# Newton-Schulz matrix square root on Trainium2: other factors for the quartics, another order on all five engines, other ways to transpose in the first steps

## The chip, the cores and the metric

The kernel runs on the 8 cores of one Trainium2 chip. Each core does an eighth of the work by itself, and nothing is exchanged. The metric is the device time of the slowest core, in microseconds (us); it is 370.17 us before the change (median of 3 runs, 369.79 to 370.18).

## The reference

The input is `(32, 32, 128, 128)` float32: 1024 matrices of 128x128, 128 of them on each core. Each pair of neighbouring matrices is normalized together to mean 0 and variance 1, then each matrix `A` goes through a Newton-Schulz iteration for its square root, and the result is added to the input:

```
normA = jnp.sqrt(jnp.sum(A2 * A2, axis=(1, 2)))
Y = A2 / normA[:, None, None]
Z = I
for _ in range(5):
    T = 0.5 * (3.0 * I - jnp.matmul(Z, Y))
    Y = jnp.matmul(Y, T)
    Z = jnp.matmul(T, Z)
sA = Y * jnp.sqrt(normA)[:, None, None]
out = x + sA
```

All iterates are polynomials of `A`, so they commute, and the kernel evaluates them with fewer products than the loop has.

## The kernel before

A core has 8 **steps** of 16 matrices, each step 4 **batches** of 4 matrices. A batch fills one bank of TensorE's accumulation memory (128 x 512 float32), and every evacuation by VectorE (DVE), ScalarE (ACT) or GpSimd (POOL) handles one batch. A "group" below is a product of all four batches of one step: 16 matrices, 32 matmul instructions in the trace, since a float32 product is carried out as two.

A step has ten groups. In their names, which the texts below use with the step's number in brackets: `aa` = A·A, giving P; `pp1` = P·P, giving Z; `y2t` = Z with A; `w2`, giving W; `ww` = W·W, giving P2; `pp2` = P2·P2, giving Q; `v` and `y4` from Q; `w4`, giving T; `y5`, the last product. A matmul takes the transpose of its left operand, so four operands of a step (A, P, W, P2) are needed both straight and transposed. They are transposed in one of two ways:
- **by TensorE**: four transposes by a matmul with the identity for each batch (`at`, `pn`, `wt`, `p2n`), then a copy from the bank;
- **by squares**: VectorE transposes all 32x32 squares in place (`transpose_blocks`, L745, into `blocks_a`, `blocks_p`, `blocks_w`), and then the squares (i,j) are brought to place (j,i). ScalarE copies those on the diagonal (L472, and L467 for P2, with four more), and the others are DMAs of 64 KB on SyncE's queue (`move_squares`, L287): 12 for A, P and W, 8 for P2. All four batches go together in one DMA, so the product that needs them waits for the last batch and the last square.

Before, `A_BY_PE, P_BY_PE, W_BY_PE = 2, 2, 1` and `P2_BY_PE = 2`: steps 0 and 1 transpose A, P and P2 by TensorE, step 0 also W, and all else goes by squares. In the last two steps VectorE takes over part of the squares of P2 and W (L799, L806).

Between the products the quartic polynomials are evaluated as `Z = P·P + h1` with `h1 = H1·(A + P1) + H_EYE`. P and W get P1 on the diagonal by GpSimd (`add_eye`, L345); ScalarE writes `h1` and `h2` (L437, L444), GpSimd adds the diagonal to them (L345 again), and VectorE adds `h` to the bank (L819, L830). The output `x + out_scale·y5` is computed by VectorE, one instruction for each matrix (L841).

Statistics of a step are taken three steps ahead: `bn_stats` over all 16 matrices, two small products with a matrix of ones (`mean_product`, `sq_product`, in bank 7) that sum over the partitions, and 20 small VectorE operations between and after them. `make_a` writes the scaled A, one batch by VectorE and three by ScalarE in a middle step.

The order of everything is written out by hand, engine by engine. TensorE's loop for step i has `ww(i)`, `pp1(i+1)`, `y2t(i+1)`, `w2(i+1)`, `aa(i+2)`, `pp2(i)`, `v(i)`, `y4(i)`, `w4(i)`, `y5(i)`. Banks are given by name: 0 to 3 (LOW) for some groups; 4, 5, 6, 4 (HIGH) for the others, where the fourth batch waits until the first is out of bank 4. SyncE's queue has, in each step, 8 moves for P2, 12 for W, 12 for P, 4 loads, 12 for A, 4 stores.

## Time and profile before

| | |
|---|---|
| time, median of 3 runs | 370.17 us (369.79 to 370.18) |
| span of the profiled execution (first to last instruction, slowest core) | 356.7 us |
| spans of the eight cores | 352.4 to 356.7 us |
| TensorE / VectorE / ScalarE / GpSimd busy | 90% / 81% / 64% / 43% of the span |
| moved by DMA | 34.16 MB in 46128 packets |

The record of the kernel before gives the profiled execution by its span; its whole time is not listed apart from the three runs, so the median of these, 13.5 us more than the span, stands beside it. "Busy" of TensorE includes time at a lower granted clock, and pieces of one instruction in a pipeline overlap, so a group of 32 that is shown as 3.74 us starts 3.57 us after the one before it.

### The profile page before, as it was taken

How to read it: one execution, taken by the hardware profiler on the slowest of the kernel's cores; microseconds unless marked ns; L12 is line 12 of the kernel's file. 1: busy time of each engine (PE TensorE's matmuls, PEld its weight loads, DVE VectorE, ACT ScalarE, POOL GpSimd, SP SyncE). 2: the span in 40 equal slices, each digit the busy share in tenths (PEclk: the TensorE clock that was granted, in tenths of full speed). 3: DMA queues.
4: the chain of work that ended last, by engine and by line, in shares of the span. 5: the costliest groups of instructions: out<-in, count | busy, mean ns of one | idle time of the engine just before them, and what ended most of it. 6: DMA issues, size and time to landing. Idle time of an engine off the chain costs nothing.

```text
span 356.7 us, 9268 instructions; the slowest of 8 cores (352.4 to 356.7 us)
## 1 busy us (share of the span) xinstructions
PE 322.2 (90%) x2738; PEld 316.0 (89%) x2738; DVE 289.5 (81%) x762; ACT 227.4 (64%) x435; POOL 154.0 (43%) x128
## 2 busy tenths in 40 slices
PE   0689989999999999799998999989989999799993
PEld 0579979999998999689988999889989999799993
DVE  4698889988998999788979899799938398969334
ACT  0176946898475994939687795959597807716220
POOL 0044475557356537280906464281908610504000
PEclk9999999999999999999999999999999999988886
DMA  6900000133516456733783366433383351102405
GB/s 178 268 27 1 3 0 2 40 77 96 148 45 168 104 141 160 168 81 88 195 181 76 82 169 154 115 84 81 86 184 76 96 128 30 32 2 65 84 0 119
DMA packets 46128, 34.16 MB, mean 96 GB/s; under 512 B 5120, under 2 KB 37888, under 8 KB 46080
## 3 DMA queue, kind: packets, MB, share of 16 engines
q1 hardware_dynamic: 46080, 33.57, 38.4%
q8 instruction: 23, 0.38, 0.5%
q14 instruction: 25, 0.20, 0.3%
HBM read 8.39 MB, written 8.39 MB: 47 GB/s over the span
## 4 chain that ended last, share of the span: by engine, by line
PE 52%; DVE 13%; SPq 12%; issue 12%; ACT 5%; DMA 3%; DVEq 0%; ACTq 0%
PE bank L1054 49%; SPq L287 10%; PE bank L1049 3%; DVE x_sb L841 3%; DMA x_sb<-x 2%; SPq L332 1%; ACT w_n L427 1%; ACT p_n L467 1%; ACT y_t L419 1%; DVE w_t L806 1%; DVE blocks_p L745 1%; DMA p_n<-blocks_p 1%; SPq L282 1%; DVE p_t L811 1%; DVE p_t L823 1%
## 5 line engine op out<-in xcount | busy, mean ns | idle before, releaser
L345 POOL TENSOR_TENSOR h<-h,eye_h 128x512 f32<-128x512 f32 x64 | 80.2, 1285 | 65.7 <-ACT h L444 59.5
L345 POOL TENSOR_TENSOR w_n<-w_n,eye_p 128x512 f32<-128x512 f32 x30 | 38.6, 1316 | 65.5 <-DVE blocks_w L745 65.5
L1054 PE MATMUL bank<-p_n,p_t 128*128 128x128 f32 x512 | 61.9, 278 | 3.0 <-DMA p_n<-blocks_p 2.5
L1054 PEld LDWEIGHTS bank<-p_n,p_t 128*128 128x128 f32 x512 | 59.6, 194 | 3.6 <-issue 3.4
L345 POOL TENSOR_TENSOR a_n<-a_n,eye_p 128x512 f32<-128x512 f32 x28 | 35.0, 1279 | 44.2 <-PE bank L1049 27.2
L834 DVE SCALAR_TENSOR_TENSOR p_t<-bank,eye 128x512 f32<-128x512 f32 x32 | 21.6, 682 | 19.4 <-PE bank L1054 19.0
L419 ACT ACTIVATE y_t<-bank 128x512 f32<-128x512 f32 x32 | 18.4, 592 | 27.8 <-PE bank L1054 27.5
L841 DVE SCALAR_TENSOR_TENSOR x_sb<-bank,out_scale,x_sb 128x128 f32<-128x128 f32 x128 | 34.3, 340 | 1.1 <-PE bank L1054 0.9
L1054 PE MATMUL bank<-zq_n,y_t 128*128 128x128 f32 x256 | 31.3, 277 | 3.2 <-ACT w_n L427 2.8
L1054 PE MATMUL bank<-a_t,a_n 128*128 128x128 f32 x256 | 31.9, 278 | 2.3 <-DVE p_t L811 1.0
L1054 PE MATMUL bank<-w_t,w_n 128*128 128x128 f32 x256 | 31.7, 284 | 2.4 <-DVE w_t L806 2.4
L411 ACT ACTIVATE a_n<-x_sb,a_bias,a_scale 128x128 f32<-128x128 f32 x76 | 31.3, 496 | 4.0 <-DVE a_bias L708 4.0
L1054 PEld LDWEIGHTS bank<-zq_n,y_t 128*128 128x128 f32 x256 | 29.7, 192 | 4.2 <-issue 4.2
L1054 PEld LDWEIGHTS bank<-w_t,w_n 128*128 128x128 f32 x256 | 30.9, 200 | 2.6 <-issue 2.6
L1054 PEld LDWEIGHTS bank<-a_t,a_n 128*128 128x128 f32 x256 | 29.7, 192 | 3.7 <-issue 3.7
L1054 PE MATMUL bank<-w_t,zq_n 128*128 128x128 f32 x256 | 31.8, 281 | 1.2 <-DVE zq_n L830 1.1
L745 DVE STREAM_TRANSPOSE blocks_p<-p_t 128x512 f32<-128x512 f32 x48 | 32.8, 689 | 0.0
L1054 PEld LDWEIGHTS bank<-w_t,zq_n 128*128 128x128 f32 x256 | 30.3, 196 | 1.9 <-issue 1.9
L1054 PE MATMUL bank<-p_t,y_t 128*128 128x128 f32 x256 | 31.4, 283 | 0.1
L745 DVE STREAM_TRANSPOSE blocks_w<-w_n 128x512 f32<-128x512 f32 x28 | 19.2, 699 | 14.7 <-ACT w_n L427 14.6
L1054 PE MATMUL bank<-y_t,zq_n 128*128 128x128 f32 x256 | 30.9, 280 | 0.1
L1054 PEld LDWEIGHTS bank<-p_t,y_t 128*128 128x128 f32 x256 | 30.6, 200 | 0.2 <-issue 0.2
(75 smaller groups left out, 592.1 us busy)
## 6 DMA issues: line engine op xcount, KB each, us to landing
x_sb<-x SPq DMA_DIRECT2D x32, 256.0 KB, 5.4
out<-x_sb SPq DMA_DIRECT2D x32, 256.0 KB, 3.9
p_n<-blocks_p SPq DMA_DIRECT2D x112, 64.0 KB, 2.0
w_t<-blocks_w SPq DMA_DIRECT2D x76, 64.0 KB, 2.0
a_t<-blocks_a SPq DMA_DIRECT2D x68, 64.0 KB, 2.0
```

The costliest lines, as they stand in the source:

```text
L282: sp.dma_start(x_sb[:, s % SLOTS, bs(b)], x_dram[s, :, bs(b)]).then_inc(x_loaded[s % SLOTS][b], 16)
L287: sp.dma_start(dst[j * SQUARE:(j + 1) * SQUARE, i], blocks[i * SQUARE:(i + 1) * SQUARE, j]).then_inc(moved, 16)
L332: sp.dma_start(out_dram[i, :, bs(b)], x_sb[:, i % SLOTS, bs(b)]).then_inc(out_stored[i % SLOTS], 16)
L345: return nc.gpsimd.tensor_tensor(tile[:, bs(b)], tile[:, bs(b)], on_batch(eye_multiple), ALU.add)
L411: ins = nc.scalar.activation(a_n[:, m], x_sb[:, s % SLOTS, m], ACT.Identity, scale=a_scale[:, s % 2, m:m + 1], bias=a_bias[:, s % 2, m:m + 1])
L419: nc.scalar.activation(y2_t[s % 2][:, bs(b)], bank[LOW[b]][:], ACT.Copy).then_inc(y2t_ready, 1)
L427: nc.scalar.activation(w_n[:, bs(b)], bank[banks[b]][:], ACT.Copy, scale=1.0 / Q_SCALE ** 2).then_inc(w_ready, 1)
L745: ins = nc.vector.transpose(batch_by_squares(blocks, b), of_banks(src[:, bs(b)]))
L834: nc.vector.scalar_tensor_tensor(t5_n(s)[:, bs(b)], bank[LOW[b]][:], -0.5 / Q_SCALE ** 2, on_batch(eye_15), ALU.mult, ALU.add).then_inc(t5 ...
L841: ins = nc.vector.scalar_tensor_tensor(x_sb[:, s % SLOTS, m], bank[HIGH[b]][:, i], out_scale[:, s % SLOTS, m:m + 1], x_sb[:, s % SLOTS, m] ...
L1049: ins = nc.tensor.transpose(bank[banks[b]][:, i], src[:, m], eye[:])
L1054: ins = nc.tensor.matmul(bank[banks[b]][:, i], lhs_t(m), rhs(m), start=True, stop=True)
```

## The change

- **Quartic with two shifts.** P is kept with one multiple of the identity added (P_T) where it is the left operand and another one (P_N) where it is the right. Their product then already holds the constant, so `h1`, `h2` and their additions go: VectorE computes `Z = H1·A + bank` in one instruction (and the same for Q with W).
- The diagonal squares of P and P2, which need the other shift, are now written by GpSimd (`diagonal`), not copied by ScalarE.
- **Last product.** ScalarE scales y5 out of the bank into `y2_t` (`y5_scaled`, 4 instructions a batch), and GpSimd adds it to x (`x_plus_y5`). Only the last step keeps VectorE's form.
- ScalarE makes all of A, apart from two batches of step 0. A and W have two buffers each.
- **Eight banks in turn.** All groups and small products take the next of the 8 banks (`turns`, `claim`); a turn waits until the one 8 turns earlier is evacuated.
- **Step 0 batch by batch.** Statistics and scales of step 0 run in three chains (batch 0, batch 1, batches 2 and 3), and step 0 goes through all its products, interleaved by batch, before `pp1(1)` starts.
- **Transposes.** By TensorE: all four operands in step 0, and P2 of the last step. All else, step 1 included, by squares; VectorE no longer moves squares at the end.
- Loads of x are issued for steps 0, 3, 1, 4, 2, and five steps are loaded ahead. The square root's table is loaded before the data is there (`warm`). The small operations are other ones (21 a chain), and the factors are computed otherwise.

```diff
-P1, P0 = -4.5, 3.375
-H1, H0 = -8.625, 24.609375
-H_EYE = H0 - H1 * P1
+P1 = -4.5
+H1 = -8.625
+P_SUM, P_PRODUCT = 6.75, 36.0 - H1 * P1
+P_T = (P_SUM + (P_SUM * P_SUM - 4.0 * P_PRODUCT) ** 0.5) / 2.0
+P_N = P_SUM - P_T
...
-        A_BY_PE, P_BY_PE, W_BY_PE = 2, 2, 1
...
+        BY_PE = dict(a={0}, p={0}, w={0}, p2={0, last})
...
+        DVE_MAKES = {0: (0, 2)}
...
+        FIRST_PARTS = [range(0, 1), range(1, 2), range(2, 4)]
...
+            load(0)
+            load(3)
+            load(1)
+            load(4)
+            load(2)
+            move_a(1)
+            move_p(1)
+            move_a(2)
+            for b in every:
+                store(0, b)
+            reload(5)
+            move_w(1)
+            move_p(2)
+            move_a(3)
+            move_p2(1)
+            move_w(2)
+            move_p(3)
+            move_a(4)
+            for i in range(2, last):
+                for b in every:
+                    store(i - 1, b)
+                move_p2(i)
+                if i + 4 <= last:
+                    reload(i + 4)
+                move_w(i + 1)
+                if i + 2 <= last:
+                    move_p(i + 2)
+                if i + 3 <= last:
+                    move_a(i + 3)
...
-            def h_plus_eye(s, tile, scaled, ready):
-                for b in range(BATCHES):
-                    pool.wait_ge(scaled, batch_done(s, b))
-                    add_eye(tile, b, eye_h).then_inc(ready, 1)
...
+            def diagonal(dst, i):
+                rows = slice(i * SQUARE, (i + 1) * SQUARE)
+                eyes = eye_pd[rows, rows].unsqueeze(1).broadcast_to([SQUARE, STEP_MATS, SQUARE])
+                return nc.gpsimd.tensor_tensor(dst[rows, i], blocks_p[rows, i], eyes, ALU.add)
...
+            def x_plus_y5(s, b):
+                pool.wait_ge(y5_ready, done(s, b))
+                nc.gpsimd.tensor_tensor(x_sb[:, s % SLOTS, bs(b)], x_sb[:, s % SLOTS, bs(b)], y2_t[s % 2][:, bs(b)],
+                                        ALU.add).then_inc(out_ready, 1)
...
+            def y5_scaled(s, b):
+                act.wait_ge(y5_ps, done(s, b))
+                act.wait_ge(*small_out_at(chain_of(s, b), OUT_SCALE_MADE))
+                for i, m in enumerate(mm(b)):
+                    ins = nc.scalar.activation(y2_t[s % 2][:, m], bank_of("y5", s, b)[:, i], ACT.Copy,
+                                               scale=out_scale[:, s % SLOTS, m:m + 1])
+                ins.then_inc(y5_ready, 1)
...
-                nc.vector.tensor_tensor(zq_n[:, bs(b)], bank[banks[b]][:], h1[:, bs(b)], ALU.add).then_inc(z_ready, 1)
+                nc.vector.scalar_tensor_tensor(zq_n[:, bs(b)], a_n[s % 2][:, bs(b)], H1, bank_of("pp1", s, b)[:],
+                                               ALU.mult, ALU.add).then_inc(z_ready, 1)
...
+            def claim(kind, s, b=0):
+                n = place[kind, s, b]
+                if n >= BANKS:
+                    pe.wait_ge(*evicted(*TURNS[n - BANKS]))
+                return bank[n % BANKS]
...
+            def ww(s, b):
+                into = claim("ww", s, b)
+                if by_pe("w", s):
+                    pe.wait_ge(wt_ready, pe_transposes_of("w", s, b))
+                elif b == 0:
+                    pe.wait_ge(w_copied, squares_of("w", s, len(DIAGONAL)))
+                    pe.wait_ge(wt_moved, squares_of("w", s, len(OFF_DIAGONAL) * MOVES))
+                pe.wait_ge(w_p1_ready, done(s, b))
+                products(into, b, lambda m: w_n[s % 2][:, m], lambda m: t_of(w_t[s % 2], m), ww_ps)
```

The tables of turns move TensorE's instructions. The first place is TensorE at the end of `w2(1)`, which is the product `zq_n,y2_t_1`. Before, from the second batch of `w2(1)` on (the rows after it are `pp2(0)`, the first `v(0)`):

```order
L1054 MATMUL bank5<-zq_n,y2_t_1 128x128 x4
L1054 MATMUL bank6<-zq_n,y2_t_1 128x128 x4
L1054 MATMUL bank4<-zq_n,y2_t_1 128x128 x4
L1054 MATMUL bank0<-p2_n,p2_t 128x128 x4
L1054 MATMUL bank1<-p2_n,p2_t 128x128 x4
L1054 MATMUL bank2<-p2_n,p2_t 128x128 x4
L1054 MATMUL bank3<-p2_n,p2_t 128x128 x4
L1035 MATMUL bank7<-mean_sum,mean_w 128x8
L1054 MATMUL bank0<-w_t_0,zq_n 128x128 x4
```

Now, from the second-last batch of `w2(1)` on, and with `ww(1)` (`w_t_1,w_n_1`), which needs the squares of W:

```order
L1369 MATMUL bank2<-zq_n,y2_t_1 128x128 x4
L1369 MATMUL bank3<-a_t_1,zq_n 128x128 x4
L1369 MATMUL bank4<-a_t_0,a_n_0 128x128 x4
L1369 MATMUL bank5<-a_t_0,a_n_0 128x128 x4
L1369 MATMUL bank6<-zq_n,y2_t_1 128x128 x4
L1369 MATMUL bank7<-a_t_0,a_n_0 128x128 x4
L1369 MATMUL bank0<-w_t_1,w_n_1 128x128 x4
L1369 MATMUL bank1<-w_t_1,w_n_1 128x128 x4
L1369 MATMUL bank2<-w_t_1,w_n_1 128x128 x4
L1369 MATMUL bank3<-w_t_1,w_n_1 128x128 x4
L1369 MATMUL bank4<-p_n,p_t 128x128 x4
```

The five groups `pp2(0)`, `v(0)`, `y4(0)`, `w4(0)`, `y5(0)` stood between `w2(1)` and `ww(1)`; now one batch of `aa(2)` does, as step 0 is finished earlier.

The second place is SyncE's queue, its first entries. Before:

```order
L282 DMA x_sb<-x 128x4x128 x16
L287 DMA a_t_0<-blocks_a 32x512 x8
L287 DMA w_t_1<-blocks_w 32x512 x12
L287 DMA p_n<-blocks_p 32x512 x12
L282 DMA x_sb<-x 128x4x128 x4
L287 DMA a_t_1<-blocks_a 32x512 x12
L332 DMA out<-x_sb 128x4x128 x4
L287 DMA w_t_0<-blocks_w 32x512 x12
```

Now:

```order
L331 DMA x_sb<-x 128x4x128 x20
L343 DMA a_t_1<-blocks_a 32x512 x12
L343 DMA p_n<-blocks_p 32x512 x12
L343 DMA a_t_0<-blocks_a 32x512 x12
L339 DMA out<-x_sb 128x4x128 x4
L331 DMA x_sb<-x 128x4x128 x4
L343 DMA w_t_1<-blocks_w 32x512 x12
L343 DMA p_n<-blocks_p 32x512 x12
L343 DMA a_t_1<-blocks_a 32x512 x12
```

The moves for A and P of step 1 are new, and W of step 1 now stands behind four sets of DMAs that belong to the steps around it.

## Rows read from the trace of the kernel before

**Rows 1.** The page: span of the slowest core.
```profile
span 356.7 us, 9268 instructions; the slowest of 8 cores (352.4 to 356.7 us)
```
**Rows 2.** TensorE's timeline: start us, us, engine, line, operation, out<-in, count [idle before].
```profile
19.10 0.63 PE L1049 MATMUL bank<-eye,a_n 128*128 128x128 f32 x4 [1.90 <-DVE a_n L732]
...
129.46 3.74 PE L1054 MATMUL bank<-w_t,w_n 128*128 128x128 f32 x32
...
210.49 3.74 PE L1054 MATMUL bank<-w_t,w_n 128*128 128x128 f32 x32
...
224.77 1.13 PE L1054 MATMUL bank<-zq_n,y_t 128*128 128x128 f32 x8 [0.58 <-ACT w_n L427]
...
232.95 0.37 PE L1039 MATMUL bank<-sq_row,sum_w 128*128 128x16 f32 x2 [0.82 <-DVE sq_row L660]
...
287.67 3.74 PE L1054 MATMUL bank<-w_t,w_n 128*128 128x128 f32 x32
...
312.43 5.37 PE L1054 MATMUL bank<-w_t,w_n 128*128 128x128 f32 x32 [2.44 <-DVE w_t L806]
...
346.43 4.44 PE L1054 MATMUL bank<-p_t,y_t 128*128 128x128 f32 x32
```
**Rows 3.** VectorE's timeline, start of the program.
```profile
17.86 1.10 DVE L732 TENSOR_SCALAR a_n<-x_sb,mean,a_scale 128x128 f32<-128x128 f32 x4
```
**Rows 4.** ScalarE's timeline, start of the program.
```profile
14.32 1.28 ACT L395 ACT_TABLE_LOAD   x1 [14.32 <-DVE roots_sq L688]
```
**Rows 5.** The page: GB/s that the DMA engines moved, 40 equal slices.
```profile
GB/s 178 268 27 1 3 0 2 40 77 96 148 45 168 104 141 160 168 81 88 195 181 76 82 169 154 115 84 81 86 184 76 96 128 30 32 2 65 84 0 119
```
**Rows 6.** One handover: a product group on TensorE, its first eviction on VectorE.
```profile
75.00 3.74 PE L1054 MATMUL bank<-a_t,a_n 128*128 128x128 f32 x32
...
76.17 0.69 DVE L811 TENSOR_TENSOR p_t<-bank,eye_p 128x512 f32<-128x512 f32 x1 [0.71 <-PE bank L1054]
```
**Rows 7.** Groups by line: shapes xcount | busy us, mean ns of one | idle before.
```profile
L841 DVE SCALAR_TENSOR_TENSOR x_sb<-bank,out_scale,x_sb 128x128 f32<-128x128 f32 x128 | 34.3, 340 | 1.1 <-PE bank L1054 0.9
L745 DVE STREAM_TRANSPOSE blocks_p<-p_t 128x512 f32<-128x512 f32 x48 | 32.8, 689 | 0.0
...
L411 ACT ACTIVATE a_n<-x_sb,a_bias,a_scale 128x128 f32<-128x128 f32 x76 | 31.3, 496 | 4.0 <-DVE a_bias L708 4.0
...
L811 DVE TENSOR_TENSOR p_t<-bank,eye_p 128x512 f32<-128x512 f32 x32 | 21.6, 678 | 2.0 <-PE bank L1054 1.8
...
L437 ACT ACTIVATE h<-a_n 128x512 f32<-128x512 f32 x32 | 17.9, 633 | 0.1
```
**Rows 8.** Line 345, GpSimd's additions: duration ns min/median/max, first and last start.
```profile
L345 POOL TENSOR_TENSOR a_n<-a_n,eye_p x28: 1262/1277/1314, 19.9 to 256.5; 128x512 f32<-128x512 f32 x28
```
**Rows 9.** Line 287, the moves of squares: SyncE's time to issue one, time to landing.
```profile
L287 SPq DMA_DIRECT2D w_t<-blocks_w x76: 507/591/1790, 74.6 to 306.8; - x76
...
DMA to landing us min/median/max: 1.9/2.0/4.0
```
**Rows 10.** SyncE's queue: start us, us from first issue to end of the last, count.
```profile
199.48 7.47 SPq L287 DMA_DIRECT2D p_n<-blocks_p  x12
...
210.54 8.46 SPq L287 DMA_DIRECT2D a_t<-blocks_a  x12
219.10 2.48 SPq L332 DMA_DIRECT2D out<-x_sb  x4
```
**Rows 11.** Span and mean granted TensorE clock of two cores.
```profile
core 0: 356.7 us, clock 0.975
...
core 5: 352.4 us, clock 0.998
```
**Rows 12.** Windows: us, busy us (x) of PE, PEld, DVE, ACT, POOL; PEclk, DMA share, GB/s.
```profile
170.90:210.50 39.60, 37.54 (x327) 36.74 (x326) 35.68 (x93) 30.04 (x59) 19.79 (x17) 1.00 0.54 131
...
312.40:351.00 38.60, 38.37 (x288) 38.03 (x288) 23.57 (x56) 11.87 (x20) 4.96 (x4) 0.83 0.18 42
```
**Rows 13.** Line 681, a small VectorE operation: duration ns min/median/max.
```profile
L681 DVE TENSOR_SCALAR var_eps<-group_sq x8: 163/590/1205, 13.2 to 235.9; 128x8 f32<-128x8 f32 x8
```

More of the change, by code:

```diff
@@ L256, in bs, with bank_of @@
+        TURNS = turns(last, first_chains)
+        place = {turn: n for n, turn in enumerate(TURNS)}
+        assert len(place) == len(TURNS)
+        def bank_of(kind, s, b=0):
+            return bank[place[kind, s, b] % BANKS]
         def bs(b):
@@ L333, in _ @@
+            for b in every:
+                store(last, b)
             for slot in range(SLOTS):
@@ L1197, in _ @@
[L1197 to L1212 removed]
+            keep_warm(8)
@@ new lines, in _ @@
+            aa(0, 0)
+            at(0, 1)
+            pn(0, 0)
+            aa(0, 1)
+            pp1(0, 0)
+            pn(0, 1)
+            at(0, 2)
+            y2t(0, 0)
+            mean_product(3)
+            pp1(0, 1)
+            at(0, 3)
+            aa(0, 2)
+            y2t(0, 1)
+            aa(0, 3)
+            sq_product(3)
+            for b in range(2):
+                w2(0, b)
+            pn(0, 2)
+            wt(0, 0)
+            pn(0, 3)
+            wt(0, 1)
+            for b in range(2, 4):
+                pp1(0, b)
@@ new lines, in _ @@
+            ww(0, 0)
+            y2t(0, 2)
+            ww(0, 1)
+            mean_product(4)
+            y2t(0, 3)
+            p2n(0, 0)
+            w2(0, 2)
+            p2n(0, 1)
+            pp2(0, 0)
+            wt(0, 2)
+            pp2(0, 1)
+            w2(0, 3)
+            for b in range(2):
+                y4(0, b)
+            wt(0, 3)
+            ww(0, 2)
+            for b in range(2):
+                v(0, b)
+            ww(0, 3)
+            sq_product(4)
+            p2n(0, 2)
@@ new lines, in _ @@
+            w4(0, 0)
+            p2n(0, 3)
+            pp2(0, 2)
+            w4(0, 1)
+            pp2(0, 3)
+            aa(1, 0)
+            for b in range(2, 4):
+                y4(0, b)
+            aa(1, 1)
+            mean_product(5)
+            for b in range(2, 4):
+                aa(1, b)
+            for b in range(2, 4):
+                v(0, b)
+            y5(0, 0)
+            w4(0, 2)
+            y5(0, 1)
+            w4(0, 3)
+            y5(0, 2)
+            sq_product(5)
@@ new lines, in _ @@
+            y5(0, 3)
+            for b in range(2):
+                pp1(1, b)
+            y2t(1, 0)
+            pp1(1, 2)
+            y2t(1, 1)
+            w2(1, 0)
+            y2t(1, 2)
+            w2(1, 1)
+            pp1(1, 3)
+            aa(2, 0)
+            w2(1, 2)
+            y2t(1, 3)
+            for b in range(1, 3):
+                aa(2, b)
+            w2(1, 3)
+            aa(2, 3)
+            for b in every:
+                ww(1, b)
+            for b in every:
+                pp1(2, b)
@@ new lines, in _ @@
+            for b in every:
+                y2t(2, b)
+            mean_product(6)
+            for b in every:
+                w2(2, b)
+            for b in range(2):
+                aa(3, b)
+            sq_product(6)
+            for b in range(2, 4):
+                aa(3, b)
+            for b in every:
+                pp2(1, b)
+            for b in every:
+                v(1, b)
+            for b in every:
+                y4(1, b)
+            for b in every:
+                w4(1, b)
@@ new lines, in _ @@
+            for b in range(3):
+                ww(last, b)
+            for b in range(2):
+                p2n(last, b)
+            ww(last, 3)
+            p2n(last, 2)
+            pp2(last, 0)
+            p2n(last, 3)
+            for b in range(1, 4):
+                pp2(last, b)
+            for b in every:
+                v(last, b)
+            for b in every:
+                y4(last, b)
+            for b in every:
+                w4(last, b)
+            for b in every:
+                y5(last, b)
```

1939 lines of the change are left out of this document (1074 added, 865 removed), and 21 rows, old and new, of the table order.

## The prediction

> **What bounds the kernel now.** I read the page first, then TensorE's timeline (start against start), then the queue of SyncE, then windows. The span is 356.7 us [rows 1]; the median time is 370.17, so 13.5 us lie around the span, which I keep. TensorE is the bound: a group starts 3.57 us after the one before it where nothing waits (its 3.74 us overlap), so 80 groups are 286 us. What matters is where it loses time:
> - Start: the first transpose of A is at 19.10 [rows 2], as the scaled A exists only from 17.86 on [rows 3]; a table load of 1.28 us lies ahead of it [rows 4].
> - Middle steps: `ww(2)` starts at 129.46, `ww(4)` at 210.49, `ww(6)` at 287.67 [rows 2], so a step takes 40.5 and then 38.6 us, against 10 groups and two small products, 35.7 + 0.35 = 36.1 (one is shown with 0.37, part of it overlap). The loss is in small waits: the fourth batch of `w2` for its bank (0.58), `sq_product` for its sum (0.82) [rows 2].
> - End: `ww(7)` waits 2.44 us for its last squares; it then takes 5.37 us and the last group 4.44 us for the same 32 instructions [rows 2]. In this window the granted clock is 0.83 of the upper level, 2.4 GHz, against 1.00 before [rows 12]. Another core had clock 0.998 throughout and was 4.3 us shorter [rows 11].
>
> **The change part by part.**
>
> *Other engines, a middle step.* VectorE loses the 16 output instructions (4.2 us) and one batch of A (1.1), from 35.7 busy [rows 12] to some 30.5. The new Z and Q also read one bank and one tile, so I price them like P, 0.68 [rows 7]. ScalarE loses 8 multiples at 0.55 and 8 squares at about 0.63 (9.4), and gains 16 scalings of y5, priced like the making of A (4 in 1.65, so 6.6), and a batch of A: 30.0 [rows 12] becomes 28.9. GpSimd loses 8 additions, gains 8 diagonals (512 elements a partition, as an addition has) and 4 additions to x, all at 1.24 each back to back: 19.8 becomes 24.8 [rows 8, 12]. All three stay under 36.1, so I cost them at nothing there; cover gone, each would set the step by its own sum. Two waits are added: the copy of `y2t(i+1)` waits for x + y5 of step i-1. ScalarE then has all its copies queued behind that. y5 leaves at 1.65 us a batch and GpSimd follows by 1.3, so the last addition ends 6.7 us after `ww(i)` starts; the copies are due at 8.2, and nothing is lost.
>
> *Start, -5.1.* Batch 0 has its own statistics, and the table is loaded early. VectorE then stands before `statistics(1,0)`, whose x is the ninth load. At the rates of [rows 5] (1.59 MB in the first 8.9 us, then 268 GB/s) 2.36 MB are in at 11.8. Two scales and A (1.1) later the first transpose is at 14.0 instead of 19.10. Bounds: 13.0 and 17.
>
> *Step 0 and `aa(1)`.* 11 groups (39.3), 64 transposes (7.0) and small products (1.6) are 47.9 us of TensorE. First one batch, then two, are in flight, and a product, its eviction and the next product take 2.1 us: product 0.89 and start of eviction 1.17 after its start [rows 6], eviction 0.68 [rows 7], handover 0.2. Going through the orders of the first 16 us, I fill 12.3 of 16.5, then lose 1.4 more: 5.6 in all (bounds 0 and 14; nearest to the fully fed 60 to 130 us would be 0, but VectorE has some 45 us of work in these 46, by my estimate: 40 evictions and transposes 25, statistics of three steps 10, small ones 10). Step 0 ends at 67.5, and `aa(1)` at 60.2, eight batch turns earlier.
>
> *Three holes in steps 1 and 2.* These follow from the squares. 12 moves take 7.5 us to issue, sometimes 8.5 [rows 10], and the last lands 2.0 (1.9 to 4.0) after its issue [rows 9]: 8.9 us from first issue to last landing, bounds 8.0 and 12.
> - `pp1(1)`: after `aa(1)` come P (0.9) and the transposes still queued on VectorE (2.6), then 8.9: 72.6. TensorE is free at 67.5: hole 5.1.
> - `ww(1)`: from 72.6, sixteen batch turns with small waits, 14.7, to 87.3. `w2(1)` ends at 86.4; copy and transpose 1.6; SyncE has just issued the load of step 5 (after `move_a(2)` and the stores), 0.7; 8.9 to land: 97.6. Between stands one batch of `aa(2)`. Hole 10.3. Before, five groups of step 0 covered this (17.9 us).
> - `pp1(2)`: its moves are queued behind those of W, 7.5 later, 105.2. `ww(1)` ends at 103.0 with a half clock spell (below). Hole 2.2.
> - A short idle before `ww(7)` made that group 1.6 us longer [rows 2]; I put 1.7 for each of the first two holes, one of them contained above.
> Then nine groups and 0.4 to `ww(2)`: 105.2 + 32.6 + 1.7 = 139.5, against 129.46: **+10.0**, with the earlier start in it.
>
> *From `ww(2)` on.* Eight banks in turn take the small waits away: a turn waits for the eviction eight turns back, long done. The next limit is SyncE: 44 moves and 8 large DMAs a step. At 0.62 us each that is 32.4, at the 8.46 for 12 of [rows 10] it is 36.7. And there is a loop: `pp2(i)` starts at T; `v`, `y4`, three batches of A, the last transpose of A end at T + 17.3; 12 moves (8.5), stores (2.5) [rows 10], 8 moves of P2 and landing (7.5) make T + 35.9, when `pp2(i+1)` is due at 36.1. So I take 36.4 a step, bounds 36.1 and 39. Four steps are 145.6, step 6 without `aa` 32.5, the last step 6 groups, 16 transposes and 1.5 of handovers, 24.7: 202.8, so TensorE ends at 342.3. Before, it went from 129.46 to 350.87: 221.4. **-18.6**, of which 12 in the steps, 6 at the end, nearly all of that the clock. Behind the last product stay 5.9 us (350.87 to 356.7), the same code.
>
> *Clock of the slowest core.* The 4.3 us between [rows 11] were clock. I keep 2 for it.
>
> Sum: 356.7 + 10.0 - 18.6 + 2 = 350.1, rounded up by 0.4 for waits not seen; with 13.5 around it **364.0 us**.
>
> TensorE's clock is the one place where a rule speaks against the gain. The rows show 1.00 in the densest middle step and 0.83 at the end [rows 12]. The Trainium skill (TensorE: Matmul & The Clock Gate, Part 1) says that a peak-current limit takes a die to 13/16 of the clock while its cores all run dense matmuls, and holds it. Held for all 80 groups, the sum would be some 50 us more by that rule; the middle steps of this trace do not agree, the end does.
>
> **The rivals.** A change within 0.2% (369.4 to 370.9) is about what a measurement cannot tell from none.
> - *VectorE clogs step 0 (slower).* Its queue is in order and holds about 100 small operations of five chains between the evictions. In the trace such an operation takes 0.16 to 1.2 us, median 0.59 [rows 13], and the long ones lie under an addition of GpSimd. If a quarter of them cost 0.8 more, VectorE has 20 us more, of which half reach TensorE: `aa(1)` at 70 instead of 60.2, time 374. It turns slower where `aa(1)` ends after 66.6. For it: 45 us of work in 46. Against: few additions of GpSimd run so early. The Trainium skill (GPSIMD Engine Reference, 1. Specifications) has the two engines share their SBUF interfaces where VectorE reads two SBUF inputs or runs in its two-port mode.
> - *SyncE bounds the middle steps.* If moves cost 0.75 (12 took up to 8.8 elsewhere; median 0.59 [rows 9]) and P2 lands late, a step takes 38.5: four times 2.1, time 372.4. Against: the loop closes at 35.9 with the slow figure for A.
> - *The lower clock spreads.* The denser product stream brings the clock of the end for long stretches: 3.57 becomes 4.27 (4.44 less the overlap of 0.17), and over 200 us that is +39: 403. For it: the end on core 0. Against: 1.00 in a middle step at 37.5 of 39.6 us busy [rows 12].
> - *The holes are smaller.* If step 0 fills nearly at once and squares land in 8.0 us, 5.6 + 3 go, and the clock stays full: 353.
> - *No gain, as the holes cancel it.* Two more us in each hole and a late start (17): 370.
>
> **How the numbers follow.** Forecast 0.60, clogged start 0.14, SyncE 0.07, clock 0.03, smaller holes 0.11, cancelled 0.05. Faster than 369.4: the forecast and smaller holes, and of the rest 0.04: 0.75. Within 0.2%: 0.05. Slower: 0.20. The range takes in the bounds that are likely together: start and step 0 -5 and +8, holes ±3, steps ±4, clock -2 and +3; it reaches from 354 to 374, which leaves out half of the smaller holes, half of the clogged start, and the clock.
>
> **What would show it.** Right: a first transpose near 14; idle of about 5 us before `pp1(1)` and 10 before `ww(1)`, released by DMA; `ww(2)` near 139; steps of 36 to 37 us from there; no wait before `ww(7)`; TensorE's end near 342. Wrong: a hole before `ww(1)` under 5 us or over 15; `aa(1)` ending after 66; steps over 38 with waits for DMA of P2; a granted clock near 0.8 in the middle steps.

## The result and the profile after

The change makes the kernel slower: 380.34 us (median of 4 runs, 378.91 to 381.8) against 370.12 us (4 runs, one more than the 370.17 above was taken from), a ratio of 1.0276 (95% interval 1.0247 to 1.0304). The forecast was 364.0 with a range to 374.

The page of the changed kernel, span, TensorE's busy time and the granted clock in 40 slices (9 is 90% or more of 2.4 GHz):

```profile
span 380.3 us, 9396 instructions; the slowest of 8 cores (374.3 to 380.3 us)
...
PE 347.3 (91%) x2722; PEld 343.3 (90%) x2722; DVE 265.9 (70%) x648; ACT 208.2 (55%) x480; POOL 180.9 (48%) x150
...
PEclk9659999969758989898898989889898898988999
```

The clock row is where before and after differ most: before it was 9 in all but the last five slices, now it is 6 and 5 in the second and third, and goes up and down from the ninth on. All eight cores had a mean clock of 0.873 to 0.906, against 0.975 and 0.998 in [rows 11]. The whole time of this profiled execution was 381.8 us, only 1.5 us over its span.

TensorE's timeline after (columns as in [rows 2]):

```profile
15.32 1.08 PE L1364 MATMUL bank<-eye,a_n 128*128 128x128 f32 x4 [2.38 <-DVE a_n L857]
...
17.96 2.04 PE L1369 MATMUL bank<-a_t,a_n 128*128 128x128 f32 x8 [0.99 <-POOL a_n L414]
...
65.29 1.13 PE L1369 MATMUL bank<-a_t,a_n 128*128 128x128 f32 x8 [0.60 <-DVE p_t L947]
...
73.39 1.13 PE L1369 MATMUL bank<-p_t,y_t 128*128 128x128 f32 x8 [0.59 <-DVE p_t L947]
78.87 3.75 PE L1369 MATMUL bank<-p_n,p_t 128*128 128x128 f32 x16 [4.35 <-DMA p_n<-blocks_p]
...
107.08 6.29 PE L1369 MATMUL bank<-w_t,w_n 128*128 128x128 f32 x32 [9.75 <-DMA w_t<-blocks_w]
115.72 5.43 PE L1369 MATMUL bank<-p_n,p_t 128*128 128x128 f32 x32 [2.35 <-DMA p_n<-blocks_p]
...
152.99 4.44 PE L1369 MATMUL bank<-w_t,w_n 128*128 128x128 f32 x32
...
193.59 3.76 PE L1369 MATMUL bank<-w_t,w_n 128*128 128x128 f32 x32
...
234.71 3.74 PE L1369 MATMUL bank<-w_t,w_n 128*128 128x128 f32 x32
```

Three things are to be seen. The holes stand where they were forecast, before `pp1(1)`, `ww(1)` and `pp1(2)`, released by the DMAs of squares, with 4.35, 9.75 and 2.35 us (5.1, 10.3 and 2.2 in the prediction). The first transposes take 1.08 us where before they took 0.63 [rows 2]: the start of step 0 runs at half clock. And behind `ww(2)` groups of 32 take 4.44 us in one place and 3.74 in the next, with no wait between them; steps are 40.6 and 41.1 us long, not 36.4. The windows (columns as in [rows 12]) show why:

```profile
17.90:27.00 9.10, 8.56 (x38) 7.85 (x39) 7.40 (x27) 1.42 (x4) 1.27 (x1) 0.50 0.65 171
...
129.00:144.00 15.00, 15.00 (x115) 15.00 (x114) 11.92 (x26) 7.16 (x15) 9.25 (x8) 0.82 0.34 83
144.30:149.50 5.20, 5.20 (x49) 5.20 (x48) 3.15 (x6) 5.20 (x14) 2.13 (x3) 1.00 0.28 68
193.60:234.70 41.10, 41.10 (x326) 41.10 (x325) 31.54 (x73) 27.54 (x65) 25.15 (x21) 0.86 0.50 123
```

In a middle step TensorE is busy for all of 41.10 us (37.5 of 39.6 before [rows 12]); VectorE has 31.5 (forecast 30.5), ScalarE 27.5 (28.9), GpSimd 25.2 (24.8). The other engines are where the sum had them. TensorE waits for nobody: it is slow by its clock, 0.86 in this step.

### The profile page after: what moved, and what is told of

It reads as the page before. It is cut to its first block, busy times and chain, and to the rows that moved or that the text cites. A ratio compares the mean times of both kernels' runs of the same rounds, so it can differ in the third digit from the quotient of the medians.

```text
span 380.3 us, 9396 instructions; the slowest of 8 cores (374.3 to 380.3 us)
## 1 busy us (share of the span) xinstructions
PE 347.3 (91%) x2722; PEld 343.3 (90%) x2722; DVE 265.9 (70%) x648; ACT 208.2 (55%) x480; POOL 180.9 (48%) x150
## 4 chain that ended last, share of the span: by engine, by line
PE 77%; SPq 9%; DVE 4%; issue 3%; DMA 3%; ACT 1%; POOL 1%; DVEq 0%; ACTq 0%; POOLq 0%
PE bank L1369 75%; SPq L343 8%; SPq L331 2%; PE bank L1364 2%; DMA x_sb<-x 1%; DMA p_n<-blocks_p 1%; DVE x_sb L954 1%; ACT a_n L534 1%; POOL a_n L414 1%; DVE blocks_p L862 1%; DMA a_t<-blocks_a 1%; DVE blocks_a L862 0%; DVE stats L756 0%; DVE a_n L857 0%; DVE fourth_u L842 0%
## 5 line engine op out<-in xcount | busy, mean ns | idle before, releaser
L427 POOL TENSOR_TENSOR p_n<-blocks_p,eye_pd 32x512 f32<-32x512 f32 x52 | 65.8, 1266 | 79.5 <-DVE blocks_p L862 73.7
L1369 PE MATMUL bank<-p_n,p_t 128*128 128x128 f32 x512 | 70.5, 301 | 6.7 <-DMA p_n<-blocks_p 6.7
L534 ACT ACTIVATE a_n<-x_sb,a_bias,a_scale 128x128 f32<-128x128 f32 x120 | 48.3, 484 | 11.3 <-DVE a_bias L814 8.4
L414 POOL TENSOR_TENSOR w_n<-w_n,eye_p 128x512 f32<-128x512 f32 x32 | 39.9, 1272 | 22.5 <-DVE blocks_w L862 17.9
L447 POOL TENSOR_TENSOR x_sb<-x_sb,y_t 128x512 f32<-128x512 f32 x28 | 34.7, 1273 | 19.8 <-ACT y_t L575 19.8
L925 DVE TENSOR_TENSOR p_t<-bank,eye_pt 128x512 f32<-128x512 f32 x32 | 21.6, 683 | 28.2 <-PE bank L1369 28.1
L1369 PE MATMUL bank<-a_t,a_n 128*128 128x128 f32 x256 | 36.9, 302 | 2.9 <-POOL a_n L414 1.4
L563 ACT ACTIVATE v_t<-bank 128x512 f32<-128x512 f32 x32 | 19.1, 596 | 36.2 <-PE bank L1369 36.1
L575 ACT ACTIVATE y_t<-bank,out_scale 128x128 f32<-128x128 f32 x112 | 29.8, 377 | 9.8 <-PE bank L1369 9.8
L1369 PE MATMUL bank<-a_t,zq_n 128*128 128x128 f32 x256 | 34.8, 296 | 0.0
L1369 PEld LDWEIGHTS bank<-a_t,zq_n 128*128 128x128 f32 x256 | 33.2, 211 | 0.3 <-issue 0.2
L1369 PE MATMUL bank<-zq_n,v_t 128*128 128x128 f32 x256 | 33.2, 291 | 0.0
```

What stands on the lines that cost most here:

```text
L414: return nc.gpsimd.tensor_tensor(tile[:, bs(b)], tile[:, bs(b)], on_batch(eye_p1), ALU.add)
L427: return nc.gpsimd.tensor_tensor(dst[rows, i], blocks_p[rows, i], eyes, ALU.add)
L447: nc.gpsimd.tensor_tensor(x_sb[:, s % SLOTS, bs(b)], x_sb[:, s % SLOTS, bs(b)], y2_t[s % 2][:, bs(b)], ALU.add).then_inc(out_ready, 1)
L534: ins = nc.scalar.activation(a_n[s % 2][:, m], x_sb[:, s % SLOTS, m], ACT.Identity, scale=a_scale[:, s % 2, m:m + 1], bias=a_bias[:, s % 2 ...
L563: nc.scalar.activation(v_t[:, bs(b)], bank_of("v", s, b)[:], ACT.Copy).then_inc(v_ready, 1)
L575: ins = nc.scalar.activation(y2_t[s % 2][:, m], bank_of("y5", s, b)[:, i], ACT.Copy, scale=out_scale[:, s % SLOTS, m:m + 1])
```

## The experiments

Below, "low" is a pair of cores (0 and 1, 2 and 3, and so on) whose mean granted clock in one execution was under 0.93; the two cores of a pair were always on the same side of that bound. "Pairs" counts pairs over all executions of a kernel. "At full clock" is short for an execution or a pair that is not low; half clock at the start and behind a hole is still in it. The experiments came in five sets. Each set ran on one chip, with the kernel before in it; the third and the fifth were on the same chip, the others on chips of their own.

### First set: is it the clock, and what are the holes worth?

`e1_after_zero` and `e2_before_zero` scale A by 0 in the changed kernel and in the one before, so their outputs are x plus nothing.

```diff
-nc.vector.reciprocal(a_scale[:, s % 2, ms], norm[:, ms]).then_inc(small, 1)
+nc.vector.tensor_tensor(a_scale[:, s % 2, ms], norm[:, ms], norm[:, ms], ALU.subtract).then_inc(small, 1)
```

> The changed kernel with the scale of A made zero, so that A is zero and every product works on zeros and multiples of the identity; the output is then not the reference's. Every instruction, wait and byte is as before. Theory 1, the granted clock depends on the current that the operands draw: the clock stays at 1.00 from the second group of ww(1) on, a group costs 3.57 us, and the 75 or so groups and the last step, which now cost about 0.5 us more each on average, give back 25 to 30 us: 351 to 355 us. Rival, the clock follows how busy TensorE is and not what it multiplies: clock 0.88 and 380 us again.

> The kernel before with A made zero in the same way (output not the reference's). The profiled execution of before had a span of 356.7 us with clock 0.975, but its runs take 370.2 us, and those of the changed kernel lie only 1.5 us over their spans. Theory 1 (the timed executions of before are held at a lower clock too, and the profiled one was not): zeros give 353 to 356 us, 1.5 us over a span of about 352.4. Rival (13.5 us lie around the span of before whatever the clock): 366 to 370 us. If both zero kernels are at full clock, their difference is what the change is worth without the clock: by the two timelines 0 to 4 us for the change.

Measured: 363.07 us (362.04 to 364.86) and 355.63 (354.84 to 356.36), beside 371.04 for the kernel before with its data. No pair was low (0 of 16 in each). For the kernel before that is to be held against 10 of 28 with its data on the same chip: the 0.81 clock goes with the data, and without it this kernel is some 15 us faster. For the changed kernel it is weaker, as the unaltered one was not in this set (its variants `e4_fill` and `e3_gap4` had 8 and 2 of 20 pairs low), and `e11_no_warm` below has 0 of 24 with full data. The result pointed at my base: its 370.12 held a low clock that its profiled execution did not show.

`e3_gap4` lets the first batch of `v`, `y4`, `y5` and `pp1` wait, from step 2 on, until the batch just before is evacuated; `e4_fill` puts dummy transposes (36, 88, 18) into the three holes.

```diff
                 if n >= BANKS:
                     pe.wait_ge(*evicted(*TURNS[n - BANKS]))
+                if kind in ('v', 'y4', 'y5', 'pp1') and s >= 2 and b == 0:
+                    pe.wait_ge(*evicted(*TURNS[n - 1]))
```

```diff
+            def dummies(into, times):
+                for _ in range(times):
+                    nc.tensor.transpose(into[:, 0], eye[:], eye[:])
...
                 into = claim("pp1", s, b)
+                if b == 0 and s in (1, 2):
+                    dummies(into, {1: 36, 2: 18}[s])
...
                 into = claim("ww", s, b)
+                if b == 0 and s == 1:
+                    dummies(into, 88)
```

> The changed kernel with four added waits a step from step 2 on: before the first batch of v, y4, y5 and pp1, TensorE waits until the batch just before is evacuated, about 1 us of idle each. Theory 2, it is the gapless stream that brings the lower clock, as the kernel before with 3.5 us of waits a step had 1.00: the clock rises to 0.95 or more, a step is 40 us as now, and the time is 376 to 381 us, hardly changed. If the clock does not depend on such gaps, steps become 44 to 45 us and the time 400 us.

> The changed kernel with dummy transposes of the identity (36, 88 and 18) in the holes before pp1(1), ww(1) and pp1(2), where TensorE now waits for moves of squares; they go to the bank that the group is about to write. Theory 1 or 2: only the half clock behind the holes goes, 1.7 to 2 us each for two or three, so 3 to 6 us less, and the 0.81 spells in the middle steps stay: 374 to 377 us. Rival, theory 3, the fall to idle and the sudden load after it set off the lower clock: without holes the middle steps have 1.00 and the time is 350 to 356 us.

Measured: 395.55 us (394.53 to 412.76) and 378.05 (360.4 to 381.35). The gaps were far dearer than I had put them: a step takes 44.1 us, 5.4 of them without a matmul, and the granted clock in it is 0.96 on the slowest core, so there is some half clock too. How the rest divides was not measured. Even so 2 of 20 pairs were low: gaps of this kind do not rule the 0.81 clock out, and whether they make it rarer can't be said without the unaltered kernel on this chip. With the holes filled 8 of 20 pairs were low, with a median span of 376.6; the others had 357.1. The low clock was now a matter of some pairs, not of all.

### Second set: does the start decide?

At the start the changed kernel has short idles between its dummies. `e5_warm` has more dummies there, `e6_fill_warm` these and the ones in the holes, `e7_fill_warm_zero` both with A scaled by 0; `e8_before_hole` is the kernel before with one idle of 10 us.

```diff
-            keep_warm(5)
+            keep_warm(14)
             mean_product(1)
...
-            keep_warm(8)
+            keep_warm(16)
             sq_product(1)
             mean_product(2)
-            keep_warm(8)
+            keep_warm(28)
```

```diff
+                if i == 0:
+                    for k in range(8):
+                        pool.wait_ge(idle_done, k) if k else None
+                        nc.gpsimd.tensor_tensor(idle[:], on_batch(eye_h)[:, 0:3], on_batch(eye_h)[:, 0:3], ALU.add).then_inc(idle_done, 1)
...
+                if i == 1:
+                    pe.wait_ge(idle_done, 8)
                 if 1 <= i < last:
                     w_w(i)
```

> The changed kernel with more dummy transposes at the start (14, 16 and 28 in place of 5, 8 and 8), so that TensorE does not idle for 1.0 to 2.4 us there. Theory A (the half clock between 8 and 27 us comes from the short idles before the first transpose): the four transposes of batch 0 take 0.6 instead of 1.08 us, the early products run at 1.07 instead of 2.04 us for 8 instructions, step 0 ends 3 to 5 us earlier, and the time falls from 380 to 375 to 377, as the 0.81 clock of the middle is untouched. Theory B (TensorE waits there for VectorE anyway): the clock is full, and the end of step 0 moves by less than 1 us; 379 to 381.

> The same start and dummy transposes in the three holes (36 before pp1(1), 88 before ww(1), 18 before pp1(2)). Theory A (idle on all eight cores brings the clock down twice: half clock behind the hole, 0.81 in spells on all cores later): spans of the undisturbed cores 348 to 352, and the median of the runs 370 to 378, since some pairs of cores still have 0.81 as in the kernel before. Rival (0.81 comes from dense work, whatever stands before it): all cores 370 to 378 in every run.

> As the last one, with A scaled by 0, so that every product is of matrices that are zero or a multiple of the identity (the output is x plus nothing). Here the clock of 0.81 should not occur. Theory A: 350 to 354 us, against 363.1 for the changed kernel with zero data and holes and 355.6 for the kernel before with zero data: the order of the change is then worth 2 to 5 us at a full clock. Rival (the rest of the half clock and the idle itself are the loss): 357 to 361.

> The kernel before, with one idle of some 10 us put in front of ww(1) at 89.6 us: GpSimd does eight small additions on a tile of its own, which TensorE waits for. Nothing else changes. Theory A (a hole on all cores is what starts the spells of 0.81): 371 plus 10 of idle, 2 to 3 of half clock, and spells of 0.81 on all eight cores behind it: 385 to 395, all cores within 1% of each other. Rival (the hole costs itself and its half clock only): undisturbed cores 364 to 368, median 381 to 384, and the pairs of cores as unlike each other as in the kernel before.

Measured: 358.29 (1 of 16 pairs low), 357.39 (2 of 20), 362.30 (0 of 16) and 382.07 us (11 of 24), beside 370.86 for the kernel before (24 of 28). `e5_warm` looked like a full proof that the start decides, 22 us from some dummies. `e8` spoke against the idle as a trigger: the other pairs kept 0.973 to 0.985 behind the hole and had a span of 365.4 us, 12.9 more than without it, so a hole costs itself and a little half clock, and low pairs were no more frequent with it. Two of its six executions went further, 395.76 and 404.08 us, with pairs at 0.81 to 0.86 in the mean; the first set had one such execution of the unaltered kernel before (392.57 us, a pair at 0.82). `e7` missed, 5 us slower than `e6`. Most of that was lost before `ww(2)`, which starts 5.9 us later in core 0 (149.54 against 143.63), in part by half clock at the start (2.05 us for eight instructions that take 1.13 in `e6`). The subtraction that makes the zeros also takes longer in the mean than the reciprocal it replaces, and lies in the chain that `make_a` waits for; how much of the 5 us is its doing was not measured. Groups by line, first of `e6`, then of `e7`:

```profile
L811 DVE RECIPROCAL a_scale<-norm 128x16 f32<-128x16 f32 (+2 forms) x10 | 2.2, 217 | 0.1
```

```profile
L811 DVE TENSOR_TENSOR a_scale<-norm 128x16 f32<-128x16 f32 (+2 forms) x10 | 6.0, 596 | 0.1
```

The zero runs say something about the clock of 0.81; as a price of the change at full clock they are no use, since the edit differs between the kernels.

`e6` shows what binds a changed kernel at full clock with no holes. TensorE's waits of its slowest core:

```profile
PE bank L1369 <- DMA p_n<-blocks_p: 7.8, 7, 1.7
PE bank L1472 <- POOL eye L409: 2.0, 1, 2.0
```

Seven waits for squares of P or P2. In core 0 `ww(2)` starts at 143.63, against 144.5 to 150.5, mostly 147, in the cores of the unaltered kernel at full clock (below), but the next three steps take 36.6, 37.9 and 37.5 us. That is the rival "SyncE bounds the middle steps", at half its size, and it takes back most of what the holes give: spans of 353.8 where `e5_warm`, holes and all, has 354.9.

### Third set: the same kernel once more

No edit in `e9_after_again`; `e10_warm_again` is `e5_warm`; `e11_no_warm` has no dummies at the start at all.

> The changed kernel once more, unaltered, since it was timed beside none of the experiments. Theory A (its start, at half clock from 8 to 27 us, decides whether the clock of 0.81 comes later; the start with more dummy transposes gave 358.3): 378 to 382, with 0.81 on all cores again. Rival (which cores get 0.81 depends on the chip and the occasion, not on the start): about 362 to 364 on this chip in most runs, i.e. what the product with zero data gave, or as often disturbed as the kernel with the longer start.

> The changed kernel with more dummy transposes at the start, as in the run that gave 358.3, once more beside the unaltered one. Theory A: 356 to 360, some 20 less than the unaltered one on the same chip. Rival (chip and occasion): within 6 us of the unaltered one, the 4 to 5 us of half clock at the start being all there is.

> The changed kernel without any dummy transpose at the start: TensorE then does only the small products of the statistics before the first transpose. Theory A (the start decides): as bad as the unaltered one or worse, 378 to 386, with 0.81 on all cores. Rival (chip and occasion): 0 to 3 us more than the unaltered one, for a start at half clock until 27 us or later.

Measured: 358.38 (2 of 24 pairs low), 356.39 (2 of 28) and 356.11 us (0 of 24), beside 370.58 (20 of 44). Theory A, that the start decides, fell: the unaltered kernel, 380.3 at first, took 358.4 here. Between the executions without a low pair the longer start makes a difference of 1.3 us (medians 357.7 and 356.4), but these executions overlap (356.5 to 358.6 and 355.2 to 358.0); without dummies all six are at 355.9 to 356.4. Nor does the longer start remove the half clock on every core. TensorE's timeline of core 6 of `e10`, the longest:

```profile
16.27 0.63 PE L1364 MATMUL bank<-eye,a_n 128*128 128x128 f32 x4 [1.35 <-DVE a_n L857]
...
22.11 2.05 PE L1369 MATMUL bank<-a_t,a_n 128*128 128x128 f32 x8 [0.38 <-POOL a_n L414]
```

TensorE's timeline of the unaltered kernel at full clock:

```profile
17.01 1.09 PE L1364 MATMUL bank<-eye,a_n 128*128 128x128 f32 x4 [3.84 <-DVE a_n L857]
...
80.38 3.75 PE L1369 MATMUL bank<-p_n,p_t 128*128 128x128 f32 x16 [4.73 <-DMA p_n<-blocks_p]
...
107.74 6.52 PE L1369 MATMUL bank<-w_t,w_n 128*128 128x128 f32 x32 [10.10 <-DMA w_t<-blocks_w]
116.16 5.44 PE L1369 MATMUL bank<-p_n,p_t 128*128 128x128 f32 x32 [1.90 <-DMA p_n<-blocks_p]
...
150.47 3.74 PE L1369 MATMUL bank<-w_t,w_n 128*128 128x128 f32 x32
...
186.94 3.74 PE L1369 MATMUL bank<-w_t,w_n 128*128 128x128 f32 x32
...
223.85 3.74 PE L1369 MATMUL bank<-w_t,w_n 128*128 128x128 f32 x32
...
260.27 3.74 PE L1369 MATMUL bank<-w_t,w_n 128*128 128x128 f32 x32
```

Steps of 36.5, 36.9 and 36.4 us: the forecast's 36.4, once the clock is granted.

### Fourth set: chance, chip or program?

`e12_before_no_warm` is the kernel before without `keep_warm(28)` and `keep_warm(6)`; `e13_no_warm_again` is `e11_no_warm`; `e14_no_warm_fill` adds the dummies in the holes to it; `e15_after_third` is unaltered.

> The kernel before without its 34 dummy transposes ahead of and between the first transposes of A. So far the clock of 0.81 came to 20 of 44 pairs of cores of the kernel before, and to 0 of 24 of the changed kernel without dummies. Theory C (the dense burst of dummies on all cores at the start is what leads to 0.81 later): no pair of cores below 0.95 in any run, 355 to 359 (352 to 355 plus 1 to 3 for a start at half clock). Rival D (0.81 comes by chance and chip; 0 of 24 was luck, or belongs to the changed kernel): as often as in the kernel before on the same chip, median 370 to 374.

> The changed kernel without its dummy transposes, once more. Theory C: again no pair at 0.81, 355.8 to 356.5. Rival D: in some of the runs a pair at 0.89 to 0.90 and 376 to 380 us.

> The changed kernel without dummies at the start, but with dummies in its three holes in step 1 and 2, so that the half clock behind them (6 to 10 us, twice) goes. From windows at half clock I expect 3 to 4 us less than without them: 352 to 353. Theory C in its narrow form (only the start matters) has no pair at 0.81 here either; if any burst of dummies does it, pairs at 0.89 come back from about 90 us on.

> The changed kernel unaltered, a third time, as the base on this chip. 356.5 to 358.6 in runs without 0.81, some 380 in those with it; by theory C 1 in 6 pairs or so are disturbed, by rival D as often as the other kernels of this call.

Measured: 354.25, 378.37, 377.23 and 378.69 us, beside 356.29. On this chip the kernel before was low in 1 of 52 pairs, and without dummies in none of 36. But 4 of its 9 executions had a pair at 0.954 and took 362.2 to 363.6: a lower clock for a shorter time, which the bound of 0.93 does not count. Every form of the changed kernel was low nearly everywhere: 19 of 20, 19 of 20 and 20 of 20 pairs. Theory C, that the dummies bring it, fell as well. With those four left out, `e12` against the kernel before has a ratio of 0.9942 (0.9924 to 0.996): a difference of 0.6%, and the only variant that beats the kernel before on its own chip with both at full clock.

`e14` has its holes filled and hardly any half clock behind them, only 0.81. Windows of it; the clock fell at about 90 us on all eight cores and came back at 251 to 253:

```profile
130.00:170.00 40.00, 40.00 (x302) 40.00 (x301) 25.15 (x50) 25.11 (x60) 23.21 (x19) 0.81 0.39 100
...
252.00:292.00 40.00, 40.00 (x360) 40.00 (x359) 32.67 (x61) 30.77 (x70) 27.46 (x23) 1.00 0.41 103
```

302 matmuls in 40 us against 360: at this clock TensorE, with nothing to wait for, does 0.84 of its full work, and a group starts 4.27 us after the one before it, not 3.57. Yet it is only 1.5 us faster than the unaltered kernel beside it: dummies in a hole don't shorten the wait for the squares, they only save the half clock behind it (`ww(2)` at 153.67 against 155.40 us, core 0 of each).

### Fifth set: the depth of the banks, and the kernel before with a low pair

`e16_four_deep` undoes one part of the change, `e17_before_look` is the kernel before for its own profile, `e18_after_fourth` the changed one as a base.

```diff
                 if n >= BANKS:
                     pe.wait_ge(*evicted(*TURNS[n - BANKS]))
+                if kind not in ("mean", "sq") and s >= 1:
+                    k = n - 4
+                    while TURNS[k][0] in ("mean", "sq"):
+                        k -= 1
+                    pe.wait_ge(*evicted(*TURNS[k]))
```

> The changed kernel, where from step 1 on a turn waits for the eviction four turns back as well as for the one eight turns back: the depth of eight banks is undone, and all else stays. Theory (0.81 hits what is dense): if the chip gives 0.81 to the unaltered kernel on all cores, this one pays less for it, as it loses 0.3 to 1 us a group in waits anyway; 378 to 388 there, with 0.81 on fewer pairs if density matters. Where the clock is full: 362 to 380. Rival (the depth was worth nothing): within 1 us of the unaltered one.

> The kernel before, unaltered, for its own profiles with a disturbed pair of cores. I expect one spell of 0.81 of 150 to 160 us on such a pair, which costs it 16 us (352.5 to 368.5), where the same spell costs a core of the changed kernel 22 to 23; its start at 40 to 60 us from the start of the span, in step 0. Rival: several short spells, or one that starts near 90 us as in the changed kernel.

> The changed kernel, unaltered, as the base on this chip. Either 356.5 to 358.6 (no 0.81), or 377 to 380 (0.81 from 90 us on for 150 to 160 us on at least one pair); nothing between them.

Measured: 360.09 (0 of 24 pairs low), 370.90 (39 of 56) and 379.43 us (7 of 24; 356.79 and 357.87 in the two executions without a low pair), beside 370.57 (45 of 68). At full clock the depth of eight is worth 360.1 - 357.3 = 2.8 us, from six executions against two: a middle step takes 37.9 to 38.1 with four, with waits for ScalarE's `y5_scaled` and others. That four-deep was never low is a hint (0 of 24 against 7 of 24 for the unaltered kernel beside it), no proof: `e11` had 0 of 24 too, and the same kernel had 19 of 20 as `e13` on another chip.

The kernel before with a low pair: TensorE's timeline of core 4 of `e17`, then windows of it, and last the first of these windows in core 0, which was not low.

```profile
56.12 3.88 PE L1054 MATMUL bank<-p_n,p_t 128*128 128x128 f32 x32
...
61.92 4.44 PE L1054 MATMUL bank<-a_t,zq_n 128*128 128x128 f32 x32
...
142.74 4.44 PE L1054 MATMUL bank<-w_t,w_n 128*128 128x128 f32 x32
...
186.17 4.44 PE L1054 MATMUL bank<-w_t,w_n 128*128 128x128 f32 x32
...
220.71 3.74 PE L1054 MATMUL bank<-zq_n,v_t 128*128 128x128 f32 x32
```

```profile
59.80:218.00 158.20, 157.69 (x1178) 157.20 (x1177) 132.62 (x349) 107.87 (x204) 75.57 (x61) 0.81 0.41 102
142.70:186.20 43.50, 43.50 (x327) 43.42 (x327) 36.94 (x94) 30.48 (x59) 22.48 (x19) 0.81 0.52 134
218.50:258.00 39.50, 37.39 (x326) 36.61 (x325) 34.92 (x90) 29.90 (x58) 19.80 (x16) 1.00 0.52 127
...
59.80:218.00 158.20, 152.97 (x1331) 150.20 (x1330) 144.97 (x388) 120.06 (x232) 85.07 (x69) 1.00 0.47 117
```

One spell from 59 to 218 us. In it TensorE hardly waits (0.5 us of 158.2), and a step takes 43.4 us; outside it waits 2.1 us in 39.5. In the same 158.2 us the other core waits 5.2 us and gets through 1331 matmuls, this one through 1178.

### All sets together

Spans are medians over pairs of the longer core, in us:

| kernel, unaltered | pairs low | span, low | span, others |
|---|---|---|---|
| before, first to third set | 10/28, 24/28, 20/44 | 369.4, 368.1, 369.1 | 353.4, 352.5, 352.9 |
| before, fourth set | 1/52 | 380.1 | 353.5 |
| before, fifth set (beside the others, and as `e17`) | 45/68, 39/56 | 368.7, 368.8 | 352.4, 352.6 |
| changed, as first timed | 16/16 | 376.6 | none |
| changed, `e9`, `e15`, `e18` | 2/24, 20/20, 7/24 | 378.4, 376.4, 377.6 | 354.2, none, 354.0 |

Between span and time lie 1.5 to 1.6 us in nearly every execution (1.6 to 2.2 in `e13`). The table holds the whole result. At full clock the change costs about 1.3 us (352.4 to 352.9 against 354.0 to 354.2, third and fifth set, one chip). A low clock mostly costs the kernel before some 16 us (27 in the one low pair of the fourth set) and the changed one 22 to 24. Low pair against low pair the change costs 7 to 9 us, the 1.3 included; that is most of the 10.2 between 370.12 and 380.34. And the time is that of the slowest core, so one low pair of four sets it.

## Why the prediction was wrong

Two steps made the forecast wrong, both on the clock: the base's 13.5 us "around the span", and the 2 us put for the clock in the sum.

*"13.5 us lie around the span, which I keep."* 1.5 us lie around a span. The other 12 go with a low pair of cores: the profiled execution (356.7) had none, only 28 us at 0.81 on cores 0 and 1 at its end. The clocks of the base's own timed executions are not on record, but in the five sets every execution of this kernel at 369.5 to 371.7 us had a low pair, and none without one took more than 360.3; 352.9 + 16 + 1.5 is 370.4, next to its 370.12. I had the two numbers side by side, and core 0 at clock 0.975 in [rows 11], and took the difference for an overhead that any kernel has.

*"I keep 2 for it."* The clock term of the sum was 2 us, and it measured 22 to 24. The rival "the lower clock spreads" was given 0.03 and 403 us. The lower clock did come for a long stretch; that the denser product stream brings it, as the rival has it, is not shown, since the kernel before has it as well. The price of a group, 4.27 in place of 3.57 us, was right. The length was not: I put 200 us of full-clock work under it. Measured are some 160 us of time (144 to 162 on the cores first timed), 134 us of full-clock work at 302 matmuls for 360, so 26 us are lost if TensorE never waits, by this estimate. The changed kernel loses 22 to 24, nearly all of it. The kernel before loses 16: its step is 3.1 us longer by its waits than the changed one (39.5 against 36.4), and the slower product stream takes that up, some 11 us in the 3.6 steps of a spell. So what the change won in the steps is lost again in a spell: 36.4 becomes 43.2 (`ww(2)` at 155.40 and `ww(3)` at 198.60 in core 0 of `e15`), while before 39.5 becomes 43.4, the same. For all 80 groups 0.7 us a group is 56 us, where the prediction says some 50. My counter-argument, 1.00 in a middle step of [rows 12], came from an execution that was spared. The Trainium skill's rule (TensorE: Matmul & The Clock Gate, Part 1: a die at 13/16 of the clock under dense matmuls) says as well that zero operands don't trip it. Level and data agree with the runs here (0.81; 0 of 48 pairs with A scaled by 0, where the other operands are multiples of the identity), though 0 of 24 was also seen with full data; that it holds a whole die while the load lasts does not, as it was on pairs of cores and for some 160 us.

*Start, -5.1.* The first transpose came at 15.32 and 17.01 (slowest cores of two profiles of the unaltered kernel), not 14.0, the later one at the upper of my bounds of 13 and 17. What I hadn't in the sum is half a clock from there to 27 us, 0.50 in the window from 17.9: 8 instructions in 2.04 in place of 1.07 us, some 4 us by my estimate. `e10` took away part of it (in its core 6 the half clock still stands from 19 to 26 us) and is 1.3 us faster, within the spread of its executions.

*Step 0, holes, `ww(2)` at 139.5.* `pp1(1)` started at 78.87 (72.6), `ww(1)` at 107.08 (97.6), `ww(2)` at 152.99, and at full clock at 144.5 to 150.5 (all cores of `e9` and `e18`). The holes themselves were right within 0.8 us; step 0 ended 7 us late, and the clock between the holes was at half for longer than 1.7 us apiece (`pp1(1)` 3.75 for 16 instructions, `ww(1)` 6.3, `pp1(2)` 5.4).

*From `ww(2)` on, 202.8.* At full clock `e9` took from 150.47 to 352.15, 201.7 us. Steps, the end without a wait before `ww(7)`, the loads of VectorE, ScalarE and GpSimd were right.

*The sum.* 350.1 for the span, plus 6 for step 0 and start, is the 356 of the slowest core at full clock; plus 22 to 24 for the low clock and 1.5 around it gives 380 to 382. Of the miss of 16.3 us the low clock is 22 to 24 and step 0 and the start 6, and the false 12 in the base hide as much of it: with the base alone put right the forecast would have been 352, farther off. At full clock, too, there is no gain: from `ww(2)` on it is 19.7 (221.4 to 201.7), but `ww(2)` itself comes 15 to 21 later; and the end at 0.83 in [rows 12] was a short spell of the base, whose absence I counted as a gain of the change.

*What stays open.* What starts a spell. In the profiles that have a long one it came at 58 to 60 us in the kernel before (`e8`, `e17`) and at 88 to 92 in the changed one (as first timed, `e4`, `e13` to `e15`), on different chips, with or without dummies and holes, which speaks for a place in the program having a part in it; but how often it comes changed with the chip and the kernel together (1 of 52 pairs for before and 58 of 60 for three forms of the changed kernel in one set; 20 of 44 and 2 of 24 in another), and on one chip also from set to set (20 of 44 and 84 of 124 for the kernel before). In the first timing it came in pieces, of 15.2 us on cores 4 to 7 and of up to 23 on the others, with full clock between them, later in one to three. Whether the density behind the eight banks raises its odds was tried once (`e16`), on a chip that was mild to the changed kernel.

## What to carry to other kernels

Before a forecast takes over the difference between the time and a profiled span, it has to be explained: here 1.5 us were overhead and 12 were a clock that the profiled execution did not have. The kernel whose TensorE never waits paid nearly in full for the low clock (22 to 24 of 26 us), the one with small waits 16, so a gain that consists in removing waits is worth as much as the clock lets it. And a variant that looks 22 us better in another set must be run beside the unaltered kernel there before a cause is named.

## What the runs showed of the hardware

- The granted clock of 0.8125 came to pairs of cores together, for 144 to 162 us in all in every profile with a low pair (59 to 218 in `e17`, 90 to 251 in `e14`), in one piece or in several, and never with A scaled by 0 (0 of 48 pairs in three kernels). Some executions without a profile had it longer: a pair at 0.815 in the mean, 404.08 us (`e8`).
- At 0.8125 TensorE did 302 matmuls in 40 us against 360 at 1.00 (`e14`), that is 0.84.
- How often it came differed between sets, chips and programs: the same changed kernel took 380.3, 358.4, 378.7 and 379.4 us as median, the same kernel before 370.6 and 356.3.
- From 15 to 27 us TensorE ran at 0.50 in the changed kernel, although its dummy transposes had begun at 2.0 us. With none at all (`e11`) the first transposes took 1.09 us as well (by the timeline; the clock in the windows reads 1.00 there), and the time was the same within 0.3 us of the longer start's.
